# Softmax exponentials of a transformer block in four pieces per quad instead of two

### What does this kernel compute?

```python
# attention sublayer (causal, 8 query heads on 2 key/value heads, T = 2048)
scores = jnp.einsum('bqhrd,bkhd->bhrqk', q, k) * scale
scores = jnp.where(causal, scores, jnp.finfo(scores.dtype).min)
probs = jax.nn.softmax(scores, axis=-1)
y = jnp.einsum('bhrqk,bkhd->bqhrd', probs, v)
...
# second sublayer: six nodes, each with an unmasked 8-head attention
for c in range(NUM_NOD):
    q = ew[c, 0] * (nodes[in_q] @ We[eq] + be[eq])
    k = ew[c, 1] * (nodes[in_k] @ We[ek] + be[ek])
    v = ew[c, 2] * (nodes[in_v] @ We[ev] + be[ev])
    o = _mha(q, k, v, Wq[c], Wk[c], Wv[c], Wo[c])
    nodes[c] = act_w[c] * o + q
```

### What was edited?

The two exponentials of a quad become four, one for each score tile and bank; each waits for its own score matmul and releases its own bank. In the causal diagonal quad they wait for the mask as before. Each V matmul waits for its own exponential instead of one for two tiles.

```diff
                 else:
-                    gPE.wait(SE, pev - 2)
-                SE.activation(out=Dp[:, g4 * 4:g4 * 4 + 2, :].rearrange("p a b -> p (a b)"),
-                              in_=psS[:, 0:1024], func=AF.Exp,
-                              bias=negC[:, negC_col:negC_col + 1], scale=1.0)
-                m0 = gSE.n
-                if not (causal and g4 == qb):
-                    gPE.wait(SE, pev)
-                SE.activation(out=Dp[:, g4 * 4 + 2:g4 * 4 + 4, :].rearrange("p a b -> p (a b)"),
-                              in_=psS[:, 1024:2048], func=AF.Exp,
-                              bias=negC[:, negC_col:negC_col + 1], scale=1.0)
-                exp_marks.append((m0, gSE.n))
-                bank_free[2] = bank_free[3] = (gSE, m0)
-                bank_free[4] = bank_free[5] = (gSE, gSE.n)
+                    gPE.wait(SE, pev - 3)
+                marks = []
+                for j in range(4):
+                    if j and not (causal and g4 == qb):
+                        gPE.wait(SE, pev - 3 + j)
+                    SE.activation(out=Dp[:, g4 * 4 + j, :],
+                                  in_=psS[:, j * 512:(j + 1) * 512], func=AF.Exp,
+                                  bias=negC[:, negC_col:negC_col + 1], scale=1.0)
+                    marks.append(gSE.n)
+                    bank_free[2 + j] = (gSE, gSE.n)
+                exp_marks.append(marks)
...
             def emit_pv_quad(g4):
-                m0, m1 = exp_marks[g4]
-                gSE.wait(TE, m0)
+                marks = exp_marks[g4]
+                gSE.wait(TE, marks[0])
                 if g4 == 0:
                     bfree(ybank, TE)
                     bfree(mbank, TE)
-                for j in range(2):
+                for j in range(4):
                     kt = g4 * 4 + j
-                    TE.matmul(out=psY_u, lhsT=vh_fn(kt), rhs=Dp[:, kt, :],
-                              start=(kt == 0), stop=(kt == n_kt - 1))
-                gSE.wait(TE, m1)
-                for j in range(2, 4):
-                    kt = g4 * 4 + j
+                    if j:
+                        gSE.wait(TE, marks[j])
                     TE.matmul(out=psY_u, lhsT=vh_fn(kt), rhs=Dp[:, kt, :],
                               start=(kt == 0), stop=(kt == n_kt - 1))
```

### What did one profiled run look like?

The page is one execution under the profiler, slowest core; times in us unless marked ns, Lnnn a source line. Parts: engine busy times, 40 slices in busy tenths (PEclk is TensorE's granted clock), DMA queues, the critical chain, the costliest instruction groups (busy, mean ns, idle before and its releaser), DMA issues.

```text
span 7401.4 us, 71194 instructions; the slowest of 8 cores (7366.4 to 7401.4 us)
## 1 busy us (share of the span) xinstructions
PE 5593.4 (76%) x22250; PEld 2083.8 (28%) x22250; DVE 1746.4 (24%) x2473; ACT 2674.8 (36%) x2888; POOL 59.1 (1%) x71
## 2 busy tenths in 40 slices
PE   6455759688796888977888968889878889656655
PEld 3111224222242222432223422224322234212211
DVE  3432230311213111132111231111321122332233
ACT  1123313356223554114652135541146521334432
POOL 0000000000000000000000000000000000000000
PEclk9667779799897999987999979999889999778776
DMA  4011022001131002320102410023200033000000
GB/s 86 12 29 29 18 63 57 17 12 23 40 86 23 12 12 52 80 57 6 23 12 54 103 26 12 12 52 80 57 13 16 12 68 98 6 20 14 24 29 23
DMA packets 179564, 271.97 MB, mean 37 GB/s; under 512 B 5696, under 2 KB 116608, under 8 KB 179222
## 3 DMA queue, kind: packets, MB, share of 16 engines
q0 software_dynamic: 69680, 111.42, 8.9%
q10 hardware_dynamic: 96128, 113.25, 4.9%
q1 hardware_dynamic: 13414, 42.76, 1.7%
HBM read 286.55 MB, written 67.11 MB: 48 GB/s over the span
## 4 chain that ended last, share of the span: by engine, by line
PE 70%; DVE 12%; ACT 7%; issue 7%; DMA 4%; DVEq 1%; ACTq 0%; SPq 0%; POOLq 0%
PE psS L57 28%; PE psA L57 27%; PE psM L57 7%; PE psY L57 7%; ACT rowb L57 4%; DVE LNw L57 3%; DVE Dm L57 3%; DVE rowb L57 3%; ACT Dm L57 2%; DVE psS L57 1%; DMA x1w<-x 1%; DVE mask_sb L57 1%; DVE x1w L57 1%; DMA A<-nsc 1%; DMA nsc<-x1w 1%
## 5 line engine op out<-in xcount | busy, mean ns | idle before, releaser
L57 ACT ACTIVATE Dm<-psS,negC 128x1024 bf16<-128x1024 f32 x1696 | 1889.7, 1114 | 1606.0 <-PE psS L57 1322.8
L57 PE MATMUL psS<-A,B 128*128 128x512 bf16 x3392 | 991.1, 414 | 134.4 <-ACT Dm L57 111.6
L57 PE MATMUL psA<-Dm,Wb 128*128 128x512 bf16 (+1 forms) x2624 | 650.0, 405 | 85.7 <-DVE Dm L57 80.8
L57 PE MATMUL psY<-Dm,Cv 128*128 128x512 bf16 x1696 | 482.5, 410 | 297.5 <-DVE Dm L57 267.4
L57 DVE CAST mask_sb<-rowb 1x512 bf16<-1x512 f32 x192 | 79.8, 415 | 2655.5 <-ACT rowb L57 2655.5
L57 PE MATMUL psA<-Dm,Cv 128*128 128x512 bf16 x1696 | 466.1, 399 | 282.0 <-DVE Dm L57 263.5
L57 PE MATMUL psM<-Dm,on_b 128*1 128x512 bf16 x1808 | 544.3, 420 | 161.4 <-ACT Dm L57 156.4
L57 PE MATMUL psS<-Dm,Wb 128*128 128x512 bf16 (+1 forms) x2624 | 593.1, 379 | 0.0
L57 PEld LDWEIGHTS psS<-A,B 128*128 128x128 bf16 x3392 | 281.3, 101 | 865.5 <-issue 795.1
L57 PE MATMUL psA<-Dm,on_b 128*1 128x512 bf16 (+1 forms) x1712 | 489.9, 411 | 8.0 <-DVE Dm L57 8.0
L57 DVE TENSOR_SCALAR Dm<-psA,be_fm 128x512 bf16<-128x512 f32 x240 | 180.2, 751 | 977.3 <-PE psA L57 939.5
(11 more groups left out here) (115 smaller groups left out, 3686.5 us busy)
## 6 DMA issues: line engine op xcount, KB each, us to landing
A<-nsc ACTq DMA_DIRECT2D x36, 1024.0 KB, 11.8
Wb<-ffn_We POOLq DMA_DIRECT2D x15, 2048.0 KB, 14.2
qsp<-Dm SPq DMA_DIRECT2D x6, 4096.0 KB, 24.7
Dm<-qsp ACTq DMA_DIRECT2D x24, 1024.0 KB, 6.5
nsc<-x1w POOLq DMA_DIRECT2D x20, 1024.0 KB, 11.2
x1w<-x ACTq DMA_DIRECT2D x32, 512.0 KB, 3.6
B<-x1b ACTq DMA_DIRECT2D x16, 1024.0 KB, 21.7
Wb<-ffn_Wv POOLq DMA_DIRECT2D x6, 2048.0 KB, 19.0
```

The source lines that it names most:

```text
L57: r = f(*a, **k)
```

### How fast was the old version?

| what | value |
|---|---|
| time before, median of 2 runs | 7659.69 us (7623.06 to 7696.32) |
| the profiled execution's own time | 7402.5 us |
| its span, slowest core (slowest of 8: 7366.4 to 7401.4) | 7401.4 us |
| TensorE matmuls busy | 5593.4 us (76%) |
| ScalarE busy | 2674.8 us (36%) |
| VectorE busy | 1746.4 us (24%) |
| chain that ended last: TensorE, VectorE, ScalarE | 70%, 12%, 7% |
| granted TensorE clock of that core | 0.859 |

### What happened to the run time?

The kernel now needs 4.1% more time.

The kernel after took 7812.62 us (median of 11 runs, 7711.88 to 7968.52), the kernel before 7549.85 us (median of 10 runs, 7424.51 to 7696.32). The ratio is 1.041, 95% interval 1.034 to 1.049: the change makes the kernel slower by 4%. In some executions of every kernel the cores of one die or of both show a lower clock and take longer; ratios are formed without these, so this one is not the ratio of the two medians.

The account below looks back on a forecast made before the run. TensorE was taken to set the pace in steady quads, and ScalarE's path at turns of a head. About 37 us lost at turns, less 10 us at query block starts, gave +27 us: 7687 us, range 7600 to 7810.

Parts of the forecast that it names:

- the size of one exponential: On ScalarE, one 128x512 exponential was put at 586 ns from the cast of that shape; four take 2.71 us.
- In a steady quad that fits, so it costs nothing.: In steady quads, four exponentials (2.71 us) fit into TensorE's 2.79 us, so the added 0.39 us costs nothing.
- The turn of a head: Where one head follows another, the path over ScalarE grows by 0.17 us, about 220 times, some 37 us.
- the first exponential starts 0.22 us sooner: In each quad, the first exponential starts one score matmul sooner, about 0.22 us, taken off the 0.39 us at turns.
- The gap between two exponentials: On ScalarE, between one exponential and the next: 0.09 us, from 2.32 - 2 x 1.114.
- Finer waits and earlier release of banks: Finer waits give back perhaps 0.4 us at 28 query block starts, about 10 us; earlier bank release gains nothing in steady quads.
- The strongest way to the other side: Exponentials of 0.65 us make quads 2.96 us, ScalarE the limit; about 200 us lost, to 7860 us; slower by over 2%: 0.15.

### Why was the prediction wrong?

**The cause of the outcome.** The change is 4.1% slower because each of the four exponentials of 512 columns takes 0.78 us of ScalarE from start to start (687 ns and a gap of 0.09 us for the wait on the one before), where one of 1024 took 1.21 us. A quad then needs 3.12 us on ScalarE, TensorE needs 2.79 us for its twelve matmuls, and ScalarE becomes the limit of the unmasked attention. When the exponentials of a quad did not wait for each other, the step fell to 0.58 us, a quad fitted again, and the kernel took 7380.0 and 7389.0 us in its two fastest executions, no more than the kernel before (7399.7 and 7407.1 us). Of the 308 us lost in the unmasked attention about 249 us are this; the rest is TensorE's clock, told below.

**The step that failed: the size of one exponential.** The prediction took 586 ns for 512 columns from the cast of that shape and got 2.71 us for a quad, gaps included. It measured 687 ns and 3.12 us. The cast has no bias operand. The same trace had a better row of that shape, which the prediction did not look up: the groups of ScalarE in the kernel before, by shape:

```profile
L57 ACT ACTIVATE A<-psA,sc_fm 128x512 bf16<-128x512 f32 x96 | 66.0, 687 | 363.2 <-PE psA L57 363.2
...
L57 ACT ACTIVATE A<-psA 128x512 bf16<-128x512 f32 x16 | 9.6, 597 | 70.3 <-PE psA L57 70.3
```

Both copy from PSUM and write bf16. The one that reads its scale from a tile takes 687 ns, the one without such an operand 597 ns; the exponential reads its bias from a tile, and came out at 687 ns to the nanosecond. From 512 to 1024 columns the time grows by 1114 - 687 = 427 ns, so, by a straight line through the two sizes (an estimate), 260 ns of every such instruction do not depend on its columns.

**"In a steady quad that fits, so it costs nothing."** This followed from the wrong size, and it turned the sign of the answer: 2.71 us is below 2.79 us, 3.12 us is above. Between the first and the second head of a block, where no stall comes between, the trace shows the limit directly: 4 x 3.12 us and 1.63 us for Ln and Exp are 14.11 us, and 14.11 us is what stands from Ln to Ln in most blocks; before it was 12.40 us.

**The turn of a head.** The mechanism held: the Ln waits for the exponentials ahead of it on ScalarE, and their length goes into the path. The size did not. The prediction had 0.17 us for each turn. It measured 0.49 us: from the first exponential of the last quad to the Ln are 3.12 us where they were 2.41 us, and the first exponential starts 0.22 us sooner, as the prediction said. Part of the miss is in its sum, which counted four gaps of 0.09 us in the new quad and one in the old; the measured lengths, each with the gap behind it, differ by 0.71 us. With TensorE's stalls filled by ten matmuls without use in both kernels, so that no clock falls behind them, a late head (third to seventh of a block) took 14.63 us before the change and 15.78 us after. The 1.15 us more are these 0.49 us of the turn and twice 0.33 us (3.12 less 2.79) of steady quads, which the prediction had at nothing; from the Ln to the next head's first V matmul nothing changed (3.97 us in both).

**What the prediction left out: the clock.** It counted TensorE's stall ahead of a head's first V matmul (2.92 us in its row, 3.00 us in the median) as idle time and no more. In the kernel before, the granted clock fell to 1.2 GHz behind 91 of these 144 stalls; after the change behind all 144, and the time at that clock in the 24 query blocks of the nodes went from 427.5 to 685.5 us. Ten matmuls without use in each stall gave back 222 us of the kernel after. Of the loss of 308 us in these blocks, 59 us are the net cost of the added stretches; 249 us remain with the clock held up. What makes the clock fall behind every stall is open: the stall grew from 3.00 to 3.22 us, but with four exponentials and the coarse waits of before it was 3.00 us again and the clock still fell behind all 144.

**What was right.** The gap between two exponentials is 0.09 us as read. Finer waits and earlier release of banks do help: with four exponentials and the coarse waits of before, the kernel took a span of 7822.4 us, against 7716.4 us with the fine ones. The strongest way to the other side named the right mechanism, ScalarE as the limit, but put one exponential at 0.65 us and the loss at 200 us; it was 0.69 us and 315 us of span, and it had a chance of 0.15, though the row of 687 ns stood in the trace. That the time after, 7812.62 us, lies only 126 us above the forecast of 7687 us is luck of the starting point: the forecast added 27 us to a time before of 7659.69 us (two runs), which is 7549.85 us over ten runs.

### What carries over to other kernels?

Before splitting an instruction, find in the trace one of the same engine, shape, memory and kind of operands, and compare the sum over a loop step, gaps for waits included, with what the limiting engine needs for that step; with the other engine at 83% (2.32 of 2.79 us), 260 ns of fixed time and a 0.09 us wait for each extra instruction were enough to change the limit. If the split is wanted, take away the waits of independent instructions on their own engine first. And a stall of TensorE is priced with what it does to the clock behind it. The stall hardly changed here (3.00 to 3.22 us in the median), yet the falls behind it went from 91 to 144 of 144; so it pays to read the granted clock behind the stalls, before and after, and not the stall alone.

### What did the runs show of the hardware that was not expected?

- ScalarE overlaps two independent exponentials by 0.11 us when the second does not wait for the first: 688 ns each, 0.58 us from start to start. With a semaphore wait for the one before, the overlap is lost and 0.09 us of gap comes on top, 0.20 us in all for each instruction.
- A scale read from a tile adds 90 ns to a ScalarE copy of 128x512: 687 against 597 ns. The exponential with its bias from a tile takes 687 ns too; one without it is in no run.
- A stall of the same length does not always have the same effect on the clock. With two exponentials for a quad, stalls of 3.00 us in the median were followed by 1.2 GHz in 91 cases of 144; with four and the same coarse waits, stalls of 3.00 us in the median were so in all 144.
- Work without use can make a kernel faster. Ten matmuls whose result nobody reads, in each of 144 stalls, took the span of the kernel after from 7716.4 to 7494.5 us; in the kernel before, on cores 0 to 3, from 7371.3 to 7401.4 us down to 7223.2 to 7245.4 us.
